# A convolution and spectral mixer: the mixer cut into eight equal slots per image at fixed lags, written out without loops, with the norm's scale applied to the tokens by GpSimd

## The diff under test

Each image has eight chunks (tokens 4, 3, 3, ... and pairs 4, 4, ..., 3). One slot g does each stage for one chunk, and each stage has its lag in slots: scale at -2, transposing at -1, widen and rows at 0, the gate's tile at 10, mix at 13, inverse at 14, inverse_rows at 29, norm at 39, its transpose at 40, up at 41, down at 42. All 565 slots (-9 to 555) are written out in the program, with constant waits; no loop and no register is left, nor the five semaphores of the passes. The statistics of both norms (the tokens' and the result's) sit in one array and share one variance and root chain per image. GpSimd multiplies the tokens by the reciprocal root before they are transposed, and the extra column is a constant 1, so that relu takes both tokens at once. tok, t2 are doubled, xn2 and xq cut to a ring; the widened result moves to banks 5 to 7, which mix, inverse and down also use, and rows and inverse_rows share bank 4. The loads of columns, of the way back and of the residual are cut in pieces with a semaphore each. The bias pass takes an even number of columns. Within a slot TensorE does columns, widen of the first half, mix, rows of the first half, inverse, down, turn, widen of the second half, up, inverse_rows, turn2 and rows of the second half; ScalarE, after what is shown, does the copies of mix, inverse, down and turn, the second relu and the copy of up.

```diff
-NC = 7
-CHUNK = (0, 4, 8, 12, 16, 19, 22, 25)
-MIXED = (0, 5, 10, 15, 19, 23, 27, 31)
+NS = 8
+CHUNKS = NS * B
+CHUNK = (0, 4, 7, 10, 13, 16, 19, 22, 25)
+MIXED = (0, 4, 8, 12, 16, 20, 24, 28, 31)
...
+def halves(n):
+    c0, c1 = tokens(n)
+    return (c0, c0 + 2), (c0 + 2, c1)
...
-            with eng.Fori(4, B - 1) as i:
-                part(i, True, True, True, True, True)
...
+        COL = ps[0:HH, 0:2, :].rearrange("p n (k t) -> p (n k) t", t=128)
+        TURNED, WIDE, ROW, MIXP, INVP, DOWNP = 2, 3, 4, 5, 6, 7
...
         @block.sync
...
+            def load_tokens(k):
+                if k >= 2:
+                    sp.wait_ge(turned, (k - 1) * NS)
+                sp.dma_start(tok[k % 2][:, :, 0:C], x1s[k]).then_inc(tok_in[k % 2], 16)
...
+                if g % NS == 7 and 0 <= g // NS + 2 < B:
+                    load_tokens(g // NS + 2)
...
         @block.gpsimd
...
+            def scale(n):
+                k, (c0, c1) = n // NS, tokens(n)
+                pool.wait_ge(scale_ready, k + 1)
+                v = tok[k % 2][:, c0:c1, 0:C]
+                nc.gpsimd.tensor_tensor(v, v, rstd[k % 2][:, c0:c1].unsqueeze(2).broadcast_to([U, c1 - c0, C]),
+                                        ALU.mult).then_inc(tok_scaled, 1)
...
+                if here(g - GATE):
+                    cut_value(g - GATE)
+                    add_sum(g - GATE)
+                if here(g - DOWN):
+                    finish(g - DOWN)
+                if here(g - SCALE):
+                    scale(g - SCALE)
...
         @block.scalar
...
+            def relu(n, part):
+                s0, s1 = halves(n)[part]
+                act.wait_ge(w1_done, 2 * n + part + 1)
+                if n:
+                    act.wait_ge(a_done, 2 * n - 1 + part)
+                nc.scalar.activation(hid[part][:, 0:s1 - s0, :].rearrange("p j h -> p (j h)"),
+                                     ps[0:U, WIDE, 0:(s1 - s0) * H], ACT.Relu).then_inc(hid_ready, 1)
...
+            for g in SLOTS_G:
+                if here(g - TURN2 - 1):
+                    out_turn2(g - TURN2 - 1)
+                if here(g - GATE):
+                    gate_value(g - GATE)
+                if here(g):
+                    relu(g, 0)
+                if here(g - GATE):
+                    gate_sum(g - GATE)
+                if g % NS == 6 and 0 <= (g + 2) // NS < B + 5:
+                    root((g + 2) // NS)
...
         @block.vector
...
+            def widen_bias(n):
+                w = (tokens(n)[1] - tokens(n)[0]) * U
+                w += w % 2
...
+            for g in SLOTS_G:
+                k, c = (g + 2) // NS, g % NS
+                if c == 6 and 0 <= k < B + 5:
+                    variance(k)
+                if here(g - DOWN):
+                    widen_bias(g - DOWN)
+                if here(g - GATE - 1):
+                    join(g - GATE - 1)
+                if here(g - NORM):
+                    normalise(g - NORM)
+                if c < 6 and 0 <= g // NS + 1 < B:
+                    token_stats(g // NS + 1, c)
+                if here(g):
+                    rows_out(g, 0)
+                if here(g - GATE):
+                    value(g - GATE)
+                    larger(g - GATE)
+                if here(g - STATS):
+                    result_stats(g - STATS)
+                if here(g - ROWS):
+                    residual(g - ROWS)
+                if here(g):
+                    rows_out(g, 1)
+                if c == 6 and 0 <= k < B + 5:
+                    inverse_root(k)
...
         @block.tensor
...
+            def columns(t):
+                p0, _, n, hf = group(t)
+                pe.wait_ge(acol_in[t % NS // 2], 16 * (t // NS + 1))
+                if t:
+                    pe.wait_ge(v_ready, t)
+                    pe.wait_ge(m_ready, t)
...
+            def rows(n, part):
+                s0, s1 = halves(n)[part]
+                pe.wait_ge(hid_ready, 2 * n + part + 1)
+                if n or part:
+                    pe.wait_ge(a_ready, 2 * n + part)
+                if upto(n - ROWS + part):
+                    pe.wait_ge(t2_ready, upto(n - ROWS + part))
```

More of the change, by code:

```diff
@@ L106, with tokens, pairs_of, here @@
 Q = 4 * S
-NC = 7
-CHUNK = (0, 4, 8, 12, 16, 19, 22, 25)
-MIXED = (0, 5, 10, 15, 19, 23, 27, 31)
+NS = 8
+CHUNKS = NS * B
+CHUNK = (0, 4, 7, 10, 13, 16, 19, 22, 25)
+MIXED = (0, 4, 8, 12, 16, 20, 24, 28, 31)
 GROUP = (0, 8, 16, 24, 31)
-PART = (0, 7, 13, 19, 25)
+PART = (0, 5, 9, 13, 17, 21, 25)
 JC = 4
-TILES = 8
 KC = 8
-HALVES = 2 * NC
 TOK = JC * U
 AR = 3
[L118 to L128, removed]
+XR = 3
+SCALE = -2
+TURN = -1
+GATE = 10
+MIX = 13
+INV = 14
+ROWS = 29
+STATS = 30
+NORM = 39
+TURN2 = 40
+UP = 41
+DOWN = 42
+FIRST = -9
+LAST = CHUNKS + DOWN + 1
+def tokens(n):
+    return CHUNK[n % NS], CHUNK[n % NS + 1]
+def pairs_of(n):
+    return MIXED[n % NS], MIXED[n % NS + 1]
+def halves(n):
+    c0, c1 = tokens(n)
+    return (c0, c0 + 2), (c0 + 2, c1)
+def here(n):
+    return 0 <= n < CHUNKS
+def upto(n):
+    return max(0, min(n, CHUNKS))
 def transform_constants():
@@ L315, in mixer_stage @@
         b2q = sb("b2q", [U, C], F16)
-        tok = sb("tok", [U, S, C + 1])
+        tok = [sb(f"tok{s}", [U, S, C + 1]) for s in range(2)]
         xnt = [sb(f"xnt{s}", [C + 1, JC, U]) for s in range(2)]
@@ L329, in mixer_stage @@
         t_res = sb("t_res", [U, S, C])
-        t2 = sb("t2", [U, S, C])
-        xn2 = sb("xn2", [U, S, C])
-        xq = sb("xq", [C, N], F8)
+        t2 = [sb(f"t2{s}", [U, S, C]) for s in range(2)]
+        xn2 = [sb(f"xn2{s}", [U, JC, C]) for s in range(2)]
+        xq = [sb(f"xq{s}", [C, TOK], F8) for s in range(XR)]
         y16 = [sb(f"y16{s}", [128, FM, TOK], F16) for s in range(2)]
@@ L336, in mixer_stage @@
         o_sb = [sb(f"o_sb{s}", [U, JC, C]) for s in range(2)]
[L337 to L342, removed]
+        bn = sb("bn", [U, 2 * S, 6])
+        mean2 = [sb(f"mean{s}", [U, 2 * S]) for s in range(2)]
+        rstd = [sb(f"rstd{s}", [U, 2 * S]) for s in range(2)]
+        diff = sb("diff", [U, 2 * S])
+        var = sb("var", [U, 2 * S])
+        sq = sb("sq", [U, 2 * S])
         ps = ctx.enter_context(nc.psum_tensor("ps", [128, 8, 512], F32))
@@ L480, in _ @@
                 nc.vector.memset(mixed[:, PAIRS_K, :], 0.0)
+                for v in tok:
+                    nc.vector.memset(v[:, :, C:C + 1], 1.0)
+                for v in y16:
+                    nc.vector.memset(v[:, :, :], 0.0)
                 then(nc.vector.memset(spec[HH:HH + 1, :, :, :], 0.0))
@@ L503, in _ @@
                 last.then_inc(w_turned, 1)
[L508 to L514, removed]
+        tok_in = [sem(f"tok_in{s}") for s in range(2)]
+        tok_scaled = sem("tok_scaled")
         turned = sem("turned")
-        turned_used = sem("turned_used")
+        xnt_ready = sem("xnt_ready")
         w1_done = sem("w1_done")
@@ L521, in mixer_stage @@
         a_stored = [sem(f"a_stored{s}") for s in range(AR)]
-        acol_in = sem("acol_in")
+        acol_in = [sem(f"acol_in{q}") for q in range(4)]
         x_done = sem("x_done")
@@ L533, in mixer_stage @@
         g_ready = sem("g_ready")
-        g_stored = sem("g_stored")
-        grow_in = sem("grow_in")
+        g_stored = [sem(f"g_stored{q}") for q in range(4)]
+        grow_in = [sem(f"grow_in{h}") for h in range(2)]
+        res_in = [sem(f"res_in{h}") for h in range(2)]
         ia_done = sem("ia_done")
-        res_in = sem("res_in")
         t2_ready = sem("t2_ready")
@@ L595, in _ @@
         def _(sp):
[L596 to L647, removed]
@@ L649, in _, with store_rows, load_columns @@
-            run_all(sp, part)
+            def store_rows(n):
+                i, (c0, c1) = n // NS, tokens(n)
+                sp.wait_ge(a_ready, 2 * n + 2)
+                sp.dma_start(a_d[i, c0:c1, :, :].rearrange("s m h -> m s h"),
+                             arow[n % AR][:, 0:c1 - c0, :]).then_inc(a_stored[n % AR], 16)
+            def load_columns(i, q):
+                for s in range(AR):
+                    sp.wait_ge(a_stored[s], 16 * uses(i * NS + NS - 1, s, AR))
+                if i:
+                    sp.wait_ge(x_done, (i - 1) * NS + 2 * q + 2)
+                src = a_d[i].rearrange("s (r p) h -> (s r) p h", p=SLOTS)
+                sp.dma_start(acol[:, GROUP[q]:GROUP[q + 1], :],
+                             src[:, GROUP[q]:GROUP[q + 1], :]).then_inc(acol_in[q], 16)
@@ L650, in _ @@
             for s in range(2):
[L651 removed]
+                sp.wait_ge(o_stored[s], 16 * CHUNKS // 2)
         @block.gpsimd
@@ L655, in _ @@
             b2 = b2q[:, :].unsqueeze(1).broadcast_to([U, JC, C])
[L657 to L679, removed]
@@ L681, in _, with cut_value, add_sum @@
-            run_all(pool, part)
-        LN_STEPS = 10
+            def cut_value(t):
+                pool.wait_ge(v_ready, t + 1)
+                v = gv[t % 2][:, 0:group(t)[2], :]
```

(212 more changed lines are left out.)

566 lines of the change are left out of this document (167 added, 399 removed).

## The computation

```python
# layer 0, x is [64, 55, 55, 96]: depthwise 25x25 kernel, taps at every third row and column
lat = conv(x, raw_kernel * mask);  x = lat * x + bias + x
# layer 1, on tokens t [64, 3025, 96]
h  = relu(bn1(layernorm(t) @ w1.T))                     # 96 -> 192
X  = fft(h, axis=tokens)
xr = relu(X.real*rd - X.imag*id + rb)
xi = relu(X.imag*rd + X.real*id + ib)
t  = t + bn2(ifft(xr + 1j*xi).real @ w2.T)              # 192 -> 96
h  = relu(q_acc(q_mul(layernorm(t)) @ q_mul(W1).T + b1))  # 96 -> 384, float8 in, float16 sums
t  = t + (q_mul(h) @ q_mul(W2).T + b2)                  # 384 -> 96
```

## Where the time went without the edit

| | before |
|---|---|
| median of 3 runs | 6,215.17 us (6,207.69 to 6,232.81) |
| profiled execution | 6,218.28 us, span 6,216.1 us |
| TensorE matmul busy | 5,297.6 us (85%) |
| VectorE busy | 4,527.8 us (73%) |
| ScalarE busy | 3,248.1 us (52%) |
| GpSimd busy | 1,951.5 us (31%) |
| granted clock of TensorE | 0.951 of full |
| DMA | 892.28 MB, mean 144 GB/s |

### One profiled run, no edit

The page is one execution under the profiler, slowest core; times in us unless marked ns, Lnnn a source line. Parts: engine busy times, 40 slices in busy tenths (PEclk is TensorE's granted clock), DMA queues, the critical chain, the costliest instruction groups (busy, mean ns, idle before and its releaser), DMA issues. The chain is left out here.

```text
span 6216.1 us, 136648 instructions
## 1 busy us (share of the span) xinstructions
PE 5297.6 (85%) x44298; PEld 4566.4 (73%) x44298; DVE 4527.8 (73%) x12660; ACT 3248.1 (52%) x6469; POOL 1951.5 (31%) x1924
## 2 busy tenths in 40 slices
PE   8999996488888888888888888888888888888887
PEld 8889996377777777777777777777777777777775
DVE  4555664457777777777777777777777777777776
ACT  0000000256666666666666666666666666666664
POOL 0000000123333333434333343334333333333343
PEclk9999998689999999999999999999999999999995
DMA  6665655355555555555555555555555555555552
GB/s 223 180 188 171 193 171 161 85 137 140 139 137 137 141 137 136 141 142 139 139 139 138 140 139 141 142 141 139 140 140 141 139 140 142 139 136 138 139 139 55
DMA packets 681435, 892.28 MB, mean 144 GB/s; under 512 B 240785, under 2 KB 629130, under 8 KB 659530
## 3 DMA queue, kind: packets, MB, share of 16 engines
q1 hardware_dynamic: 610124, 800.99, 50.7%
q10 hardware_dynamic: 71174, 89.35, 4.7%
HBM read 505.60 MB, written 384.61 MB: 143 GB/s over the span
## 5 line engine op out<-in xcount | busy, mean ns | idle before, releaser
L664 POOL TENSOR_TENSOR spec<-spec,gc 96x400 f32<-96x400 f32 (+1 forms) x512 | 488.7, 955 | 2473.3 <-DVE spec L864 2473.3
L1007 PEld LDWEIGHTS ps<-fb,acol 100*96 100x96 f32 x7936 | 778.8, 170 | 316.0 <-DVE gv L868 233.7
L1007 PE MATMUL ps<-fb,acol 100*96 100x100 f32 x7936 | 815.4, 257 | 124.2 <-DVE gv L868 116.2
L675 POOL TENSOR_TENSOR z<-z,b2q 121x384 f16<-121x384 f16 (+1 forms) x448 | 397.4, 887 | 1560.0 <-ACT z L779 1560.0
L989 PE MATMUL ps<-hid,fa 121*128 121x384 f32 (+1 forms) x1792 | 708.6, 477 | 187.5 <-DVE arow L854 106.7
L707 ACT ACTIVATE hid<-ps,rstd 121x192 f32<-121x192 f32 x1600 | 602.7, 432 | 482.8 <-PE ps L978 482.6
L1034 PE MATMUL ps<-w2t,spec 97*100 97x96 f32 x3968 | 718.2, 264 | 19.1 <-DVE spec L875 19.1
L259 DVE SCALAR_TENSOR_TENSOR xout<-cps,xin 114x351 f32<-114x351 f32 (+3 forms) x512 | 402.4, 786 | 443.0 <-PE cps L286 443.0
L1036 PE MATMUL ps<-w2t,spec 96*100 96x96 f32 x3968 | 702.3, 260 | 0.0
L667 POOL TENSOR_SCALAR gv<-gv 96x400 f32<-96x400 f32 (+1 forms) x512 | 663.9, 1297 | 106.4 <-DVE gv L868 106.3
L854 DVE COPY arow<-ps 128x384 f32<-128x384 f32 (+1 forms) x896 | 454.3, 507 | 323.9 <-PE ps L989 293.7
(11 more groups left out here) (101 smaller groups left out, 11296.9 us busy)
## 6 DMA issues: line engine op xcount, KB each, us to landing
a_d<-arow SPq DMA_DIRECT2D x256, 384.0 KB, 3.6
acol<-a_d SPq DMA_DIRECT2D x64, 1200.0 KB
grow<-g_d SPq DMA_DIRECT2D x128, 600.0 KB, 7.4
tok<-x_d SPq DMA_DIRECT2D x64, 1134.4 KB
t_res<-x_d SPq DMA_DIRECT2D x64, 1134.4 KB
acol<-a_d SPq DMA_DIRECT2D x64, 1125.0 KB
a_d<-arow SPq DMA_DIRECT2D x192, 288.0 KB, 5.1
xin<-in_x SPq DMA_DIRECT2D x256, 211.5 KB, 5.7
```

The lines of the kernel that those rows point to most:

```text
L1007: last = nc.tensor.matmul(ps[0:HH, 2 - 2 * (t % 2) + n // 4, 128 * (n % 4):128 * (n % 4) + Q], acol[:, p0 + n, hf * HH:(hf + 1) * HH], fb[ ...
```

## Expected

It took TensorE's matmuls plus 0.6 us idle to bound a slot at 9.2 us. Conv and constants 1,115 us, 470 full slots 4,324 us and 94 filling or draining slots 520 us gave 5,960 us, range 5,740 to 6,170 us.

## Timing with the edit

Faster: a run takes 4.4% less time than it did.

The changed kernel takes 5,940.17 us (median of 4 runs, 5,928.7 to 5,944.44) against 6,215.64 us before in the same runs: a ratio of 0.956, 95% interval 0.954 to 0.958, or 275 us less.

The account below looks back on a forecast made before the run.

Parts of the forecast that it names:

- even slots whose inputs are a slot old: In the mixer, stages spread evenly so nearly every input is made a slot earlier, cutting TensorE's 1.3 us idle per eighth.
- The length of an image before, put at 79.9 us: In the mixer before the change, one image was said to take 79.9 us, 799 us for 10 images.
- A slot's matmul time: On TensorE, 8.6 us of matmuls in the 9.99 us that an eighth of an image took before.
- A slot with 0.6 us of idle left, 9.2 us in all: In a full mixer slot, TensorE's idle time was estimated to fall from 1.3 to 0.6 us, giving 9.2 us per slot.
- the single bank that inverse_rows, the residual and rows share: Inside a slot, inverse_rows, residual and the second rows share one bank, named among what remains; no separate size given.
- Columns, the other suspect: Inside a slot, columns was to wait for the gate of the tile before; no separate size given.
- the tokens' load, which had been feared to come late: Rival: load one slot ahead of its statistics comes late, single banks chain engines, slot 10.0 us or more, 6,330 us; slower 0.10.
- VectorE would have 4 us less per image: On VectorE, one variance chain instead of two and a 364-column bias pass together save about 4 us per image.
- GpSimd's products would be free because GpSimd is far from full: GpSimd, with 3.85 us of work per eighth, gains eight products of about 0.8 us and does not become the limit.
- The gain in the bias pass from an even column count: On VectorE, the odd 363-column bias pass at 533 ns goes to 364 columns, part of about 4 us less per image.
- ScalarE 3 us less per image: On ScalarE, hid needs 16 activations instead of 25 of 432 ns, about 3 us less per image.
- The sum: Whole kernel: conv and constants 1,115 us, 470 full slots 4,324 us, 94 filling or draining slots 520 us, total 5,960 us.

## Looking back

### Why the prediction of the time was right, and which of its steps were not

- **The gain comes from even slots whose inputs are a slot old: right, and the main cause.** An image with all stages running went from 77.3 us on average to 71.6 us. At an equal clock the comparison is this: images of the kernel before whose granted clock was 1.00 throughout took 75.8 us, with TensorE busy for 65.0 us and idle for 10.8; after the change TensorE was busy for 64.7 us and idle for 7.0. So 4.2 of the 5.7 us remain at an equal clock, and 3.8 of them are idle time that was closed. The waits of down and columns left the head of TensorE's list. Taking the lag away from inverse alone made the changed kernel 177 us slower (6,117.16 us), with 0.5 us of waiting for ScalarE's copy in each slot. Two rival causes are out: writing out the loop in the kernel before gave 42 us of the 275 (6,167.35 us), and moving the scale to GpSimd cost time. With the scale put back on ScalarE the changed kernel took 5,798.18 us, 411 us below the kernel before in its rounds (6,209.13): that is what the schedule with its doubled buffers and its single variance chain brings, and the scale's move gives about 142 us of it back. The buffers and the chain were not tried apart from the lags.
- **The length of an image before, put at 79.9 us: misread.** It was 799 us divided by the ten images whose columns matmuls lie in that window, but columns fills only part of an image's time, and the window holds more than ten images. Ten images take from 3,045.3 us, where the first of these matmuls start, to 3,821.1 us, where the eleventh image's do: 77.6 us each. A slot's matmul time was therefore put too high, at 8.6 us; after the change it was 8.07 us (541.13 of 600 us, times 8.95).
- **A slot with 0.6 us of idle left, 9.2 us in all: near by luck.** The slot took 8.95 us. TensorE's idle time in it was 0.88 us, half as much again as forecast, and its matmul time 0.5 us less; the two errors had opposite signs.
- **The limit of a slot: the single bank that inverse_rows, the residual and rows share was named rightly.** The ring is VectorE's whole work of a slot (8.0 us) plus 0.79 us in which it waits for the second half of rows, which had waited for the residual. With inverse_rows and the residual each moved one place earlier the wait fell to 0.27 us, the slot to 8.57 us and the time to 5,754.22 us. Columns, the other suspect, did not wait at all, and the tokens' load, which had been feared to come late, made nobody wait: between 3,000 and 3,600 us the only wait for a transfer was GpSimd's for its output buffer, 15.8 us in all.
- **VectorE would have 4 us less per image: wrong.** It went from 60.9 us (465.12 of 600 us, times the 78.5 us that the images of that stretch took) to 64.0 us (535.99 of 600, times 71.6). Two things were left out of the forecast. The first is that VectorE's passes that only touch SBUF stretch beside GpSimd: between 3,000 and 3,736 us, 11 bias groups of three met no GpSimd operation and took 0.255 us a pass (the group's length by three), and 37 that ran almost wholly beside one took 0.554. The cast took 0.92 us in all 32 cases in which it ran alone. The gate's pass that reads PSUM took 0.62 us in 54 cases beside GpSimd in the kernel before, and 0.62 us alone in 61 cases after. The second is the eighth chunk: 24 bias passes an image instead of 21, and 8 casts instead of 7, of 0.92 us or more whatever their width. With the scale on ScalarE, where GpSimd's products are gone and the eighth chunk stays, VectorE's work was 60.4 us per image (524.03 of 600, times 69.1), still only 0.5 us less than before. The single variance chain did save something: the chain's instructions took 4.6 us an image instead of 6.0.
- **GpSimd's products would be free because GpSimd is far from full: wrong.** Their length was right (714 ns measured, 0.8 us estimated), but they ran beside VectorE's bias pass and cast, on the ring. The same products at a time when VectorE reads PSUM gave 5,828.47 us, 112 us less with no work removed. The other 30 us between this and the 5,798.18 us without the products were not traced to a cause.
- **The Trainium skill on this.** "SBUF — State Buffer", section "SBUF: two separate sides", says that VectorE and GpSimd share a port pair which is held as an exclusive lock for a whole instruction, that VectorE takes it in its two-port modes, or with two inputs in SBUF against a GpSimd operation that reads SBUF, and that VectorE's own pair never waits. The trace agrees as far as it goes: 0.255 against 0.554 us for the 16-bit pass in SBUF, and 0.62 us unchanged for the gate's pass, which has one input in PSUM and one in SBUF. In which of VectorE's modes the 16-bit pass ran, no row here shows.
- **The gain in the bias pass from an even column count: there was none.** With all stages running the mean pass took 542 ns at 364 columns and 533 at 363. Single passes that met no GpSimd operation took 0.306 us at 363 columns (14 cases, kernel before) and 0.307 us at 364 (520 cases, kernel after). Neighbouring passes overlap a little, so a single one lasts longer than the third of a group given above.
- **ScalarE 3 us less per image: too much.** 50.6 us became 49.5 us. The activations to hid alone fell from 10.8 to 6.7 us, but ScalarE's instructions overlap: before, their durations add up to 58.8 us an image, of which it was busy for 50.6, and most of what was saved lay in that overlap.
- **The sum: two terms missed in opposite directions, which is luck.** The full slots were put at 470 x 9.2 = 4,324 us and took 4,196; constants, filling and draining were put at 25 + 520 = 545 us after the convolution's 1,090 and took 364 + 277 = 641. The long pipeline's ends cost 140 us more than the old one's 501 us. 128 us too much and 96 too little left 5,960 close to 5,940.
- **The clock was left out.** In the kernel before, TensorE stood at the lower of its two levels, 1.2 GHz, for 6.8 us in each of the images that took 78.5 us (granted clock 0.96), for 3.4 us in those that took 77.5 (0.98), and not at all in those that took 75.8 (1.00). In one such place (3,040 to 3,044 us) TensorE was busy for only 1.91 of 4 us, the clock was 0.85, and in the next 4 us 0.72. The same pause of 2.2 us stood in every image, also in those without such a fall, so the pause alone does not bring it. After the change no pause of TensorE in a full image was longer than 1.5 us, and the clock was 1.00 in the whole full stretch. With a stall put in once per image, by GpSimd waiting 9.6 us for a scale, it fell back to 0.97. So about 1.5 of the 5.7 us per image, the difference between 77.3 and 75.8, is the clock, and comes on top of the closed gaps.

### What to carry to other kernels

Give each stage of a pipeline a lag of one whole slot, then look for the one buffer that still passes hands twice within a slot: there the ring closes, and moving its two users one place earlier was worth 3% more. Before work is moved to GpSimd because GpSimd is idle, look at what VectorE does at that time: beside passes from PSUM the products cost about 30 us instead of 142, beside 16-bit passes in SBUF it took them from 0.255 to 0.554 us, and it stretched casts too. A longer pipeline pays for its ends once: count them in slots, at the pace that latency sets; here they took 641 us against 501. Take the length of a repeated piece from the start of one to the start of another, and not from a window divided by a count of instructions that come in blocks.

### What the runs showed of the hardware that was not expected

The 16-bit add-and-max pass over 364 columns takes 0.255 us alone and 0.554 us beside a GpSimd operation, the float16 to float8 cast over 1,092 columns 0.92 us alone and 1.55 us in the one case wholly beside it. Alone, the cast takes 0.92 us over three runs of 363 or 364 columns and over one run of 1,452 columns alike. The add of two SBUF operands over 400 columns in join goes from 0.552 to 1.00 us (58 and 3 cases). Statistics of 96 columns take 0.18 to 0.19 us either way.

The written-out program of 128,533 instructions moved 8.2 MB on the two instruction queues, against 1.9 MB before.
